# Value pass with one wide spread per chunk, a new order of its steps, and other places for the edge scatters

## The diff under test

In the value pass the three bf16 parts of a tile's maxima now lie side by side, so that one matmul of 24 columns for each chunk takes the place of three of 8 columns, and VectorE adds the three parts with a reduce. TensorE turns chunk group j+1 and spreads group j before it sums group j-2. The one-hots have six places instead of four. VectorE's register loads for the tile numbers come after the weighing, and the two blocks ahead of the pass (a memset of the accumulator; a memset of the second table and the splitting into parts) are folded into the pass's own block. The 782 scatters are dealt out anew, with the last 26 in the hops' block, and their semaphore is split into four, so that each load of an extra block waits for its own share.

```diff
 def scatter_edges(m, pool, n):
-                                m.t_val[:, c:c + 1], None).then_inc(m.s_scatter, 16)
+                                m.t_val[:, c:c + 1], None).then_inc(m.s_scatter[c // (2 * P)], 16)
...
 def layer_norm(...):
-                scatter_edges(m, pool, scatter[0])
                 for k, at in enumerate(halves):
+                    scatter_edges(m, pool, scatter[k])
                     pool.wait_ge(s_var, k + 1)
                     pool.tensor_tensor(rstd[:, at], var[:, at], m.minus_half[:, at], ALU.pow).then_inc(s_rstd, 1)
-                scatter_edges(m, pool, scatter[1])
+                scatter_edges(m, pool, scatter[2])
...
 def value_pass(...):
-    span = heads
+    span, HOTS = heads, 6
...
-        hot = sb("_hot", [P, RING, U, P])
+        hot = sb("_hot", [P, HOTS, U, P])
-        parts = ctx.enter_context(nc.sbuf_tensor(tag + "_parts", [P, 3, NT, span], BF16))
+        parts = ctx.enter_context(nc.sbuf_tensor(tag + "_parts", [P, NT, 3 * span], BF16))
+        tops = sb("_tops", [P, U, heads])
...
+                def turn(j, s):
+                    pe.wait_ge(s_oh, j + 1)
+                    for u in range(U):
+                        last = pe.transpose(m.ps_t[:, s % 2, u * P:(u + 1) * P], hot[:, j % HOTS, u, :], m.ident[:, :])
+                    last.then_inc(s_tr, 1)
+
                 def body(j, s, i):
                     k = s % 2
-                    pe.wait_ge(s_oh, j + 1)
-                    for u in range(U):
-                        last = pe.transpose(m.ps_t[:, k, u * P:(u + 1) * P], hot[:, s, u, :], m.ident[:, :])
-                    last.then_inc(s_tr, 1)
-                    if began(j - 2):
-                        total(j - 2, (s + 2) % RING)
+                    if within(j + 1):
+                        turn(j + 1, (s + 1) % RING)
                     tiles = tiles_of_chunks(nc, m, ENG.PE, j)
                     pe.wait_ge(s_trc, j + 1)
                     after(pe, s_d, j - 1)
                     for u in range(U):
-                        for part in range(3):
-                            last = pe.matmul(m.ps_k[:, k, u * span:(u + 1) * span], hot_t[:, k, u, :],
-                                             parts[:, part, bass.ds(tiles[u], 1), :], start=(part == 0), stop=(part == 2))
+                        last = pe.matmul(m.ps_k[:, k, u * 3 * span:(u + 1) * 3 * span], hot_t[:, k, u, :],
+                                         parts[:, bass.ds(tiles[u], 1), :], start=True, stop=True)
                     last.then_inc(s_ex, 1)
+                    if began(j - 2):
+                        total(j - 2, (s + 2) % RING)
...
                 def stage(j, s):
-                    after(act, s_sum, j - 3)
-                    one_hot_act(act, m, hot[:, s, :, :], j).then_inc(s_oh, 1)
+                    after(act, s_sum, j - HOTS + 1)
+                    one_hot_act(act, m, hot[:, j % HOTS, :, :], j).then_inc(s_oh, 1)
...
+                def spread_tops(j, k):
                     dve.wait_ge(s_ex, j + 1)
-                    spread = m.ps_k[:, k, 0:U * span].rearrange("p (u h) -> p u h", u=U)
-                    dve.tensor_tensor(diff[:, k, :, :], m.R[:, cols(j), R_BIAS:R_BIAS + heads], spread[:, :, 0:heads],
-                                      ALU.subtract)
+                    dve.tensor_reduce(tops[:, :, :], m.ps_k[:, k, 0:U * 3 * span].rearrange("p (u k h) -> p u h k", u=U, k=3),
+                                      AX, ALU.add)
...
                 def body(j, s, i):
-                    if began(j - 2):
-                        add(j - 2, s % 2)
+                    k, adding = s % 2, began(j - 2)
+                    if within(j + 1):
+                        spread_tops(j + 1, 1 - k)
+                    if adding:
+                        dve.wait_ge(s_sum, j - 1)
+                        add(k, 0)
+                        add(k, 1)
+                    dve.drain()
+                    if adding:
+                        add(k, 2)
+                        add(k, 3)
+                    if within(j + 1):
+                        differences(j + 1, 1 - k)
                     weigh(j, s, i)
-                    if within(j + 1):
-                        differences(j + 1, (s + 1) % RING)
+                    if began(j - 1):
+                        held["tiles"] = tiles_of_chunks(nc, m, ENG.DVE, j - 1)
                     dve.drain().then_inc(s_wr, 1)
...
 def feed_forward(...):
             def _(pool):
+                scatter_edges(m, pool, 13)
                 for i in range(NT // B):
...
-    value_pass(nc, sem, m, "v0", H0, 494)
+    value_pass(nc, sem, m, "v0", H0, 456)
...
-    project_rows(nc, sem, m, "oproj", normalised, m.w_o[:, :], residual, scatter=24)
-    layer_norm(nc, sem, m, "ln1", ..., scatter=(16, 14))
+    project_rows(nc, sem, m, "oproj", normalised, m.w_o[:, :], residual, scatter=34)
+    layer_norm(nc, sem, m, "ln1", ..., scatter=(5, 3, 21))
     feed_forward(nc, sem, m, m.own, m.own)
-    layer_norm(nc, sem, m, "ln2", ..., scatter=(16, 14))
-    layer_norm(nc, sem, m, "ln_l0", ..., scatter=(18, SCH))
+    layer_norm(nc, sem, m, "ln2", ..., scatter=(5, 3, 21))
+    layer_norm(nc, sem, m, "ln_l0", ..., scatter=(8, 5, 12))
...
 def appnp_layer(nc, sem, m):
-                sp.wait_ge(m.s_scatter, 16 * SCH)
                 for hop in range(HOPS):
                     first = hop * VT
                     for k in range(XT):
+                        if hop == 0:
+                            sp.wait_ge(m.s_scatter[k], 16 * min(2 * P, SCH - k * 2 * P))
                         load(TILES + k, first + k, 0)
...
             def _(pool):
+                scatter_edges(m, pool, SCH)
                 for t in range(TILES):
                     pool.wait_ge(s_var, t + 1)
```

More of the change, by code:

```diff
@@ L857, in allocate @@
     m.adj = m.adj_dram[0:ADJ, :].rearrange("(r c) o -> r (c o)", c=1 << LO_BITS)
-    m.s_scatter = ctx.enter_context(nc.semaphore("edges_scattered"))
+    m.s_scatter = [ctx.enter_context(nc.semaphore(f"edges_scattered{k}")) for k in range(XT)]
     m.scattered = 0
@@ L1011, in _, with layer_norm @@
                 in_rounds(NT // B, 2, body)
-def layer_norm(nc, sem, m, tag, rows, gain=None, shift=None, add=None, scatter=(0, 0)):
+def layer_norm(nc, sem, m, tag, rows, gain=None, shift=None, add=None, scatter=(0, 0, 0)):
     s_var, s_rstd = sem(tag + "_variance"), sem(tag + "_rstd")
@@ L1347, in value_pass @@
     s_d, s_p, s_wr = sem(tag + "_differences"), sem(tag + "_weights"), sem(tag + "_weighted")
-    s_sum, s_acc = sem(tag + "_summed"), sem(tag + "_added")
+    s_sum, s_acc, s_parts = sem(tag + "_summed"), sem(tag + "_added"), sem(tag + "_parts_made")
     W = D + heads + NREL
-    span = heads
+    span, HOTS = heads, 6
     with ExitStack() as ctx:
@@ L1353, in sb @@
             return ctx.enter_context(nc.sbuf_tensor(tag + name, shape, F32))
-        hot = sb("_hot", [P, RING, U, P])
+        hot = sb("_hot", [P, HOTS, U, P])
         hot_t = ctx.enter_context(nc.sbuf_tensor(tag + "_hot_t", [P, 2, U, P], BF16))
-        parts = ctx.enter_context(nc.sbuf_tensor(tag + "_parts", [P, 3, NT, span], BF16))
-        rest = sb("_rest", [P, NT, span])
+        parts = ctx.enter_context(nc.sbuf_tensor(tag + "_parts", [P, NT, 3 * span], BF16))
+        tops = sb("_tops", [P, U, heads])
         diff = sb("_diff", [P, 2, U, heads])
@@ L1393, in total @@
                     for u in range(U):
-                        last = pe.matmul(m.ps_o[:, k, u // 2, (u % 2) * W:(u % 2 + 1) * W], hot[:, s, u, :],
+                        last = pe.matmul(m.ps_o[:, k, u // 2, (u % 2) * W:(u % 2 + 1) * W], hot[:, j % HOTS, u, :],
                                          weighted[:, k, u, :], start=True, stop=True)
                     last.then_inc(s_sum, 1)
+                def turn(j, s):
[3 more added lines that the diff above has]
+                    last.then_inc(s_tr, 1)
                 def body(j, s, i):
                     k = s % 2
-                    pe.wait_ge(s_oh, j + 1)
-                    for u in range(U):
-                        last = pe.transpose(m.ps_t[:, k, u * P:(u + 1) * P], hot[:, s, u, :], m.ident[:, :])
-                    last.then_inc(s_tr, 1)
-                    if began(j - 2):
-                        total(j - 2, (s + 2) % RING)
+                    if within(j + 1):
+                        turn(j + 1, (s + 1) % RING)
                     tiles = tiles_of_chunks(nc, m, ENG.PE, j)
@@ L1409, in body @@
                     for u in range(U):
-                        for part in range(3):
-                            last = pe.matmul(m.ps_k[:, k, u * span:(u + 1) * span], hot_t[:, k, u, :],
-                                             parts[:, part, bass.ds(tiles[u], 1), :], start=(part == 0), stop=(part == 2))
+                        last = pe.matmul(m.ps_k[:, k, u * 3 * span:(u + 1) * 3 * span], hot_t[:, k, u, :],
```

(60 more changed lines are left out.)

## What the kernel has to compute

```python
# layer 0: attention over edges, 8 heads, then projection and feed-forward
scores = jnp.sum(q[src] * k[dst], axis=-1) / math.sqrt(D) + edge_bias
mx = jax.ops.segment_max(scores, dst, num_segments=N)
ex = jnp.exp(scores - mx[dst])
den = jnp.maximum(jax.ops.segment_sum(ex, dst, num_segments=N), 1e-08)
out = jax.ops.segment_sum(v[src] * (ex / den[dst])[:, :, None], dst, num_segments=N)
x = layer_norm(x + out.reshape(N, HID) @ oW + ob, ln1_g, ln1_b)
h = jax.nn.gelu(layer_norm(x @ f1W + f1b, lnf_g, lnf_b), approximate=False)
x = layer_norm(x + h @ f2W + f2b, ln2_g, ln2_b)
# layer 1: five hops
for _ in range(5):
    agg = jax.ops.segment_sum(norm * h[row], col, num_segments=n)
    h = (1.0 - ALPHA) * agg + ALPHA * x
# layers 2 and 3: graph attention, relational convolution
```

## Where the time went without the edit

| what | us |
|---|---|
| time, median of 3 (lowest, highest) | 8971.96 (8971.63, 8984.04) |
| profiled execution, its own time | 8983.9 |
| its span in the profile | 8982.4 |
| TensorE busy in the span | 6684.9 |
| VectorE busy | 5006.0 |
| GpSimd busy | 4321.3 |
| ScalarE busy | 3105.0 |
| mean granted TensorE clock | 0.719 |

### One profiled run, no edit

How to read it: one execution, slowest core, us unless ns; L and a number is a source line. 1 busy time by engine, 2 the same in 40 slices (tenths; PEclk the granted TensorE clock), 3 DMA queues, 4 the chain that set the end, 5 groups by cost and what they waited for, 6 DMA issues and landing times. The chain is left out here.

```text
span 8982.4 us, 152361 instructions
## 1 busy us (share of the span) xinstructions
PE 6684.9 (74%) x40123; PEld 5145.7 (57%) x40123; DVE 5006.0 (56%) x17909; ACT 3105.0 (35%) x8333; POOL 4321.3 (48%) x4382
## 2 busy tenths in 40 slices
PE   6347777599552999999999957766367776677775
PEld 4247777577441666666666646555255554277775
DVE  3557777566645444444444456666655555644444
ACT  1035544488321000000000046666266664133332
POOL 0367777477765000000000147777177775077775
PEclk9556656799775999999999955555555555866555
DMA  3679888433100555555555522222322223222223
GB/s 105 91 190 282 279 279 278 107 87 86 39 1 28 187 188 191 187 187 186 191 188 188 179 50 55 54 53 54 37 54 54 54 54 46 118 52 52 52 52 51
DMA packets 611629, 1048.13 MB, mean 117 GB/s; under 512 B 197092, under 2 KB 440404, under 8 KB 575954
## 3 DMA queue, kind: packets, MB, share of 16 engines
q1 hardware_dynamic: 412834, 743.13, 26.0%
q0 software_dynamic: 151584, 282.98, 13.9%
q10 hardware_dynamic: 46480, 13.69, 1.0%
HBM read 851.64 MB, written 187.79 MB: 116 GB/s over the span
## 5 line engine op out<-in xcount | busy, mean ns | idle before, releaser
L1877 PE MATMUL ps_o<-hop_parts,hop_adj 128*128 128x384 bf16 x12985 | 2153.9, 326 | 159.4 <-ACT hop_parts L1903 159.4
L1877 PEld LDWEIGHTS ps_o<-hop_parts,hop_adj 128*128 128x128 bf16 x12985 | 1271.0, 98 | 1002.1 <-issue 157.1
L1910 POOL TENSOR_TENSOR a_d<-hop_norm,minus_half 128x1 f32<-128x1 f32 x49 | 44.4, 907 | 2264.6 <-DVE hop_norm L1959 2264.6
L2134 POOL DMA_INDIRECT g2p_got<-table_g,src_idx x832 | 820.0, 986 | 428.4 <-issue 221.5
L1521 POOL DMA_INDIRECT r_got<-table_r,rel_idx x832 | 809.2, 973 | 431.4 <-issue 213.3
L2134 POOL DMA_INDIRECT g1p_got<-table_g,src_idx x832 | 817.1, 982 | 320.6 <-issue 234.9
L797 POOL DMA_INDIRECT adj_dram<-t_val,t_idx x782 | 827.7, 1058 | 295.8 <-issue 252.7
L1125 POOL DMA_INDIRECT a_got<-table_vq,src_idx x832 | 804.0, 966 | 338.7 <-issue 237.4
L1009 ACT COPY g1w_t<-ps_t 128x512 f32<-128x512 f32 x5 | 2.9, 585 | 2280.5 <-PE ps_t L993 2280.5
L2285 DVE TENSOR_TENSOR gat_sums<-gat_sums,ps_o 128x132 f32 (+1 forms) x1560 | 454.2, 291 | 381.3 <-issue 374.7
L2177 PE MATMUL ps_o<-g2p_weighted,g2p_hot 128*128 128x129 f32 x1664 | 497.9, 454 | 150.4 <-DVEq L2313 130.1
(11 more groups left out here) (520 smaller groups left out, 14007.9 us busy)
## 6 DMA issues: line engine op xcount, KB each, us to landing
hop_adj<-adj_dram SPq DMA_DIRECT2D x265, 1568.0 KB, 6.8
adj_dram<-zeros SPq DMA_DIRECT2D x53, 1568.0 KB
acc<-key_dram SPq DMA_DIRECT2D x208, 256.0 KB, 4.4
rows_dram<-a_got SPq DMA_DIRECT2D x208, 256.0 KB, 4.4
v_rows<-rows_dram SPq DMA_DIRECT2D x208, 256.0 KB
table_r<-rel_o SPq DMA_DIRECT2D x50, 512.0 KB, 2.6
a_got<-table_vq,src_idx POOLq DMA_INDIRECT x832
g1p_got<-table_g,src_idx POOLq DMA_INDIRECT x832
```

Of the source, the lines that this page charges most:

```text
L1877: last = pe.matmul(bank(at), adj[slot][:, s * P:(s + 1) * P], rows(hop, s), start=(s == 0), stop=(s == TILES - 1 and extra))
L2134: pool.indirect_dma_start(got[:, j % STEPS, u, :], None, table, bass.IndirectOffsetOnAxis(ap=m.src_idx[:, c:c + 1], axis=0)).then_inc(s_ga ...
```

## Forecast, written ahead of the run

The prediction took GpSimd's scatters to close the value pass before and after; 52 + 16 - 13 + 2.5 + 11 - 4 = 64.5 us saved gave 8907 us, range 8880 to 8950 us.

## Timing with the edit

Run time went down by 0.86%.

| kernel | median us (lowest to highest) | ratio to before, 95% interval |
|---|---|---|
| before | 8971.79 (8966.18 to 8984.04), 6 runs | 1 |
| after | 8896.22 (8892.25 to 8898.89), 6 runs | 0.9914 [0.9902, 0.9926] |

The change takes 75.6 us off, 0.86%. The profiled execution of the kernel after spans 8893.8 us, 88.6 us less than that of before. Some 12 us of this come from before having been profiled in one of its longer runs (8983.9 us, against its median of 8971.8).

What follows compares the result with a forecast made beforehand.

Steps and rivals of the forecast that it cites:

- scatters close the pass: Value pass: GpSimd's scatters end it before and after the change; the chunk chain would end near 2285 us.
- 52 + 16 = 68: Value pass: 38 fewer scatters at 1.37 us save 52 us; folding two VectorE blocks into the pass saves some 16 us.
- The step of 2.8 us: Value pass: estimated chunk step after the change with hand-overs, against about 3.1 us before; 582 us in all.
- VectorE hides its register loads: Value pass: VectorE gains a small reduce but its register loads are hidden; no separate size given.
- The start: Ahead of the first scatter: of GpSimd's 28.35 us idle, some 16 us gained by folding in two VectorE blocks.
- What is given back: Output projection: ten more scatters, where GpSimd already ends with VectorE, cost 13 us.
- The two norms: ln1 and ln2: GpSimd stays the last, with one scatter less each, 2.5 us gained together.
- The feed-forward: Feed-forward's start: 13 scatters fit into GpSimd's 18.4 us idle, so no cost.
- The last norm: Last norm: 25 scatters in place of 34, 11 us less.
- the first hop: Hops' block: 26 scatters take over 33 us beside the splits and first three extra blocks; 4 us of stall allowed.
- Half the clock, the rival: Value pass: TensorE granted half its clock, 4.1 us or more a step, kernel near 9110 us; slower had chance 0.11.
- The sum: Whole kernel: gains and costs add up to 64.5 us saved, so 8907 us.

## Looking back

### Why the prediction was right, and where only its sum was

**Main cause.** The value pass is 58.6 us shorter (713.3 to 654.7 us, from the settling of the scatter tables to the power behind the pass), because both of the chains that run in it became shorter at once: the 494 scatters became 456 and start 18.3 us earlier, and the chunk step went from 3.10 to 2.96 us. The pass ends with the later of the two. With the new pass and the old places of the scatters, VectorE was done 42 us before them, and the kernel gained 0.24%; with the old pass and the new places, GpSimd waited 49 us for VectorE, and it gained 0.19%. Together they gain 0.86%, or 75.6 us, of which some 28 us lie in passes that the change does not touch (see the end of this part).

**That scatters close the pass before the change, right, and after it, wrong.** They were last by 13.6 us before. The prediction had them last afterwards too, with the chunk chain done 20 us earlier. The scatters ended at 2300.3 us and the chain at 2309.0 us. The scatters' end itself came 63.8 us earlier where 52 + 16 = 68 were counted: they started 18.3 us earlier, but 38 fewer of them saved 45.5 us and not 52, as each took 1.39 us where it had taken 1.375. The chain then held the pass 8.7 us longer, the power followed 3.5 us sooner, and the pass gave 58.6 us.

**The step of 2.8 us was mis-sized; it measured 2.96 us.** It was summed from TensorE's work and hand-overs. The step is half of a loop through ScalarE's exponential and one-hots, the cast or TensorE's turn, the spread and VectorE's work, 5.9 us for two steps. With the cast put ahead of the one-hots and the spread ahead of the turn it fell to 2.56 us and the kernel took 8864.7 us. With narrow spreads in the new order, 1.03 us more in the loop, it rose to 3.48 us and the kernel took 9008 us; there TensorE was busy 95% of the time too, so its own work may be part of that.

**"VectorE hides its register loads", right, and worth more than the text gave it.** The wide spread alone in the old pass left the step at 3.16 us, TensorE waiting 1.3 us of it: the kernel took 8965 us, 15 us more than with the old pass and the same places. In these kernels the wide spread pays only with the new order, and the new order, with narrow spreads, made the kernel slower than before (9008 us).

**The start, right.** 16 us were counted, 18.3 measured.

**What is given back.** Ten more scatters in the projection cost 13.4 us (13 counted). The two norms gave 4.6 us (2.5 counted). The feed-forward took 2.4 us where none was counted: the 13 scatters at its start were to fit into GpSimd's 18.4 us of idle time there, and ended 1.3 us after the data for its first power were ready.

**The last norm and the first hop, each wrong and nearly cancelling.** The last norm with what follows gave 23.7 us where 11 were counted, and the first hop took 23.2 us where 4 were counted. Most of both differences comes from the last of all scatters. Its landing took 12.7 us, and where no scatters followed in the hops' block 17 to 19 us passed until that block began, against 6.3 us in the kernel after: the 12.7 us between 19.0 and 6.3 are what the last norm gave beyond the 11. In the first hop TensorE waited 19.06 us for the fourth extra block, where 4 us of stall were allowed. Had the last scatter landed in 2.1 us like the median one, some 8.5 us of that wait would be left (an estimate from these numbers), about what the 26 scatters took beyond the 33 us counted (40.9 us). A further 4.1 us went to slower matmuls around the wait, at a granted clock down to 0.77 behind it. The balance was 0.5 us gained for 7 counted. Against the other new places the hops' block still pays: with the 26 scatters issued in the last norm instead, the kernel took 8924.6 us.

**Half the clock, the rival, did not come.** That rival was TensorE at half its clock, with a kernel of 9110 us. TensorE kept a granted clock of 1.00 over 500 us of the pass, 400 of them busy.

**The sum was right in part by luck.** What the prediction argues about brought 47.9 us of the 64.5 counted. The rest of the measured 75.6 us lies in passes that the change does not touch. The first graph-attention pass alone, from its first to its last gather, took 1069.4 us before and 1053.1 us after. The eight profiled kernels split cleanly: 1049.7 to 1053.1 us in the five with the new value pass, 1066.8 to 1069.4 in the three with the old. A gather's mean, over 900 us of the pass, was 958 to 963 ns in the former and 981 to 984 in the latter. So these 16 us belong to the change, but by what means no run here shows. For the remaining 11 us or so nothing was isolated; the score pass (1091.7 to 1100.3 us) and the relational pass (1054.9 to 1067.1) vary between profiles without such a split.

### What to carry to other kernels

Where two chains run side by side in a stage, read off when each of them ends before costing a change to one. A shortening is worth only what it takes off the later one, so rebalance both in one change and judge neither half alone.

An engine that is 96% busy need not be the only bound: look at the engine behind it, with its register loads and drains counted. When no engine is full, follow the hand-overs over two or more steps; a piece of work that nobody waits for yet (here the one-hots) can stand inside the loop merely by its place in the order.

### What the runs showed of the hardware

**A scatter waits for VectorE's long adds.** When VectorE's closing add of 7.66 us (both inputs in SBUF) overlapped a scatter, that scatter took 8.41 us instead of 0.97. GpSimd's timeline of the kernel before:

```profile
2350.09 0.97 POOL L797 DMA_INDIRECT adj_dram<-t_val,t_idx  x1 [0.30 <-issue]
2351.36 8.41 POOL L797 DMA_INDIRECT adj_dram<-t_val,t_idx  x1 [0.30 <-issue]
2360.08 0.97 POOL L797 DMA_INDIRECT adj_dram<-t_val,t_idx  x1 [0.30 <-issue]
```

The longest one was 7.28 us in the kernel with the new pass and the old places, and 7.26 us in the one with the cast ahead, where the add fell on scatters too. In the kernels where the scatters had ended before the add, the longest scatter of all was 3.7 us and none in the pass took over 1.51 us. The Trainium skill, on its page "SBUF — State Buffer", section "Who interferes with whom", says that a VectorE instruction with two SBUF inputs contends with a GpSimd instruction that reads SBUF; its section "Summary: rules for kernel authors" says that the second to issue then waits until the first is done. By that rule, the trace agrees: the scatter ended 0.84 us after the add. The first of these sections also infers that this kind of VectorE instruction (`tensor_tensor`) does not stall a DMA that GpSimd issues; for this scatter, whose list of places lies in SBUF, the measurement says otherwise.

**The scatters' pace changes with the pass beside them.** From 1800 to 2200 us their mean was 1064 ns with a step of 2.96 us, 1033 ns with 3.10 (before), 1016 ns with 3.16 (wide spread in the old pass), 1020 ns with 3.48 (narrow spreads) and 981 ns with 2.56 us (cast ahead), so it does not simply follow the step's length. A step of 2.56 us is two periods of 1.27 us of an undisturbed scatter; a fixed phase that misses VectorE's weighing (two SBUF inputs, 0.68 us) would explain the lowest mean, but this was argued, not tested.

**The last scatter lands late.** It took 12.3 to 13.3 us in the kernel after and in the four others whose trace tells its landing, all with the new pass, with a median of 2.1 us over the last 270 scatters of each. In the two with the old pass and the new places the trace does not tell the landing of the last 14; there the longest that it tells, 7.0 and 6.9 us, is that of the second scatter in the hops' block, like the 6.5 us of the first two there in the kernel after. It is not that nothing follows the last one: in the kernel with the new pass and the old places, scatters with 9 to 19 us free behind them landed in 2.1 us. The last one is also the only one with padding in it, 96 of its 128 rows (100,000 edges fill 781 scatters and 32 rows); no run tested that. The Trainium skill, on its page "DMA: Bandwidth & Descriptors", section "Anatomy of one DMA — SWDGE (gpsimd) path", gives about 2.0 us as the fixed cost of such a DMA: the median agrees, the last one does not, and the cause stays open.

**The granted clock does not follow the busy share alone.** It was 1.00 (2.4 GHz) with TensorE busy 59% (wide spread in the old pass), 67% (cast ahead) and 80% (after) of the time, and also at 95.5% before; with the narrow spreads in the new order, at 95%, it was 0.94 over 500 us, so that some of that time was at the lower level, 1.2 GHz.
